# Graph attention and experts: one table row for x1 and x, V read per group, Sqrt for Ln and Exp, tanh weights, the Wo product last

## The edit

Nodes stores x1 + bo and x + beta as one row of a table `xx` and no longer stores V in the layout of the post stage. Post reads V, x1 and x per group; V comes straight from the K/V table, in one DMA for each head. The inverse square roots of post are Sqrt on ScalarE and reciprocal on VectorE in place of Ln and Exp. The weight of a token is sent to the experts as the difference of its two logits, and becomes 0.5 + 0.5 tanh(d / 2) there. The buffers of a group lie in the space of the weights of experts 4 to 7, which are loaded at the start of experts. The product with Wo comes late in TensorE's round, the message's copy late in ScalarE's, and the second half of the pipeline starts one to three rounds later.

```diff
             def store(t):
                 sp.wait_ge(xo_ok, t.n + 1)
-                sp.dma_start(rows(a["x1v"], t.n * P, P)[:, 0:D], xo[t.slot][:, 0, :]).then_inc(xo_out[t.slot], 16)
-                sp.dma_start(rows(a["xb"], t.n * P, P), xo[t.slot][:, 1, :]).then_inc(xo_out[t.slot], 16)
+                sp.dma_start(rows(a["xx"], t.n * P, P), xo[t.slot][:].rearrange("p k d -> p (k d)")).then_inc(xo_out[t.slot], 16)
                 sp.wait_ge(kv_ok, t.n + 1)
                 sp.dma_start(rows(a["kvtab"], t.n * P, P), kv[t.slot][:]).then_inc(kv_out[t.slot], 16)
-                for w in range(WPT):
-                    sp.dma_start(rows(a["x1v"], t.n * P, P)[:, D + w * HD:D + (w + 1) * HD].rearrange("(h n) d -> n h d", n=WIN),
-                                 kv[t.slot][w * WIN:(w + 1) * WIN, D:ROW].rearrange("n (h d) -> n h d", h=HEADS)).then_inc(kv_out[t.slot], 16)
...
-MIX_AT = turns_after(lambda i: LAST[i] + Y_LAG + 1)
-TURN_AT = turns_after(lambda i: MIX_AT[LAST[i]] + 2)
-CHOOSE_AT = tuple(TURN_AT[LAST[i]] + 2 for i in range(GROUPS))
+MIX_AT = turns_after(lambda i: LAST[i] + Y_LAG + 2)
+TURN_AT = turns_after(lambda i: MIX_AT[LAST[i]] + 3)
+CHOOSE_AT = tuple(TURN_AT[LAST[i]] + 3 for i in range(GROUPS))
...
-            def load_x1v(n):
-                wait(sp, y_ok, n - X1 + 1)
-                sp.dma_start(x1v[n % X1][:], rows(a["x1v"], n * P, P)).then_inc(x1v_in[n % X1], 16)
+            def load_own(i):
+                if i >= 2:
+                    sp.wait_ge(fix_ok, LAST[i - 2] + 1)
+                for h in range(HEADS):
+                    sp.dma_start(own[i % 2][h * WIN:(h + 1) * WIN, 0:SIZES[i], :].rearrange("n t (w d) -> n (t w) d", d=HD),
+                                 rows(a["kvtab"], FIRST[i] * P, SIZES[i] * P)[:, D + h * HD:D + (h + 1) * HD]
+                                 .rearrange("(w n) d -> n w d", n=WIN)).then_inc(own_in[i % 2], 16)
...
-            for n in range(GMAX):
-                load_sums(n)
-                if n < X1:
-                    load_x1v(n)
+            load_sums(0)
+            load_own(0)
+            load_x1(0)
+            for n in range(1, GMAX):
+                load_sums(n)
+            load_own(1)
+            load_x1(1)
+            load_xb(0)
+            load_xb(1)
...
             def mean_of(i):
                 v.wait_ge(y_ok, LAST[i] + 1)
-                link(v.tensor_scalar(mean1[:, span(i)], sum1[:, span(i)], 1.0 / D, None, ALU.mult))
+                v.tensor_scalar(mean1[:, span(i)], sum1[:, span(i)], 1.0 / D, None, ALU.mult)
+                v.wait_ge(sd1_ok, i + 1)
+                link(v.reciprocal(rs1[:, span(i)], sd1[:, span(i)]))
...
-                act.activation(l1[:, span(i)], ssq1[:, span(i)], ACT.Ln, bias=g.eps[:, 0:1], scale=float(D) ** -3).then_inc(l1_ok, 1)
-                act.wait_ge(l1_ok, i + 1)
-                act.activation(rs1[:, span(i)], l1[:, span(i)], ACT.Exp, scale=-0.5).then_inc(rs1_ok, 1)
+                act.activation(sd1[:, span(i)], ssq1[:, span(i)], ACT.Sqrt, bias=g.eps[:, 0:1], scale=float(D) ** -3).then_inc(sd1_ok, 1)
...
             for r in range(ROUNDS):
-                if 0 <= r - 1 < NT:
-                    mT_of(r - 1)
-                for n in due(TURN_AT, r - 1):
-                    xT_of(n)
-                if 0 <= r - Y_LAG < NT:
-                    ssq1_of(r - Y_LAG)
...
+                if 0 <= r - Y_LAG - 1 < NT:
+                    ssq1_of(r - Y_LAG - 1)
+                for n in due(MIX_AT, r - 1):
+                    ssq2_of(n)
...
+                for n in due(TURN_AT, r):
+                    xn_of(n)
+                if r < NT:
+                    mT_of(r)
                 for n in due(TURN_AT, r - 1):
                     xT_of(n)
...
-                if r % 7 == 4 and r // 7 < E - 2:
-                    load_w(act, a, g, r // 7)
+                if r % 9 == 4 and r // 9 < E // 2:
+                    load_w(act, a, g, r // 9)
...
             for r in range(ROUNDS):
+                if r < NT:
+                    turn_m(r)
+                for n in due(TURN_AT, r - 2):
+                    router(n)
                 if 0 <= r - 1 < NT:
                     out(r - 1)
                 for n in due(TURN_AT, r - 1):
-                    router(n)
-                for n in due(TURN_AT, r):
                     turn_x(n)
-                if r < NT:
-                    turn_m(r)
...
-            for e in (E - 2, E - 1):
+            for e in range(E // 2, E):
                 load_w(sp, a, g, e)
...
                 v.tensor_tensor(yb[t.par][:], py[:], b2[:, bass.ds(e * D, D)], ALU.add).then_inc(yb_ok, 1)
+                v.wait_ge(th_ok, t.n + 1)
+                v.tensor_scalar(share[t.par][:], th[b % 4][:], 0.5, 0.5, ALU.mult, ALU.add).then_inc(share_ok, 1)
+                v.wait_ge(share_ok, t.n + 1)
                 v.wait_ge(yb_ok, t.n + 1)
-                v.tensor_scalar(y[b][:], yb[t.par][:], line[b][:, 1:2], None, ALU.mult).then_inc(y_ok, 1)
+                v.tensor_scalar(y[b][:], yb[t.par][:], share[t.par][:, 0:1], None, ALU.mult).then_inc(y_ok, 1)
...
             def h_of(t):
                 b = t.par
+                act.wait_ge(to_ok, t.n + 1)
+                wait(act, y_ok, t.n - 3)
+                act.activation(th[t.slot % 4][:], line[t.slot][:, 1:2], ACT.Tanh, scale=0.5).then_inc(th_ok, 1)
                 for j in two:
```

More of the change, by code:

```diff
@@ L427, in _ @@
                 n = (NT + 3 - i) // 4
-                sp.wait_ge(xo_out[i], 32 * n)
-                sp.wait_ge(kv_out[i], (16 + 16 * WPT) * n)
+                sp.wait_ge(xo_out[i], 16 * n)
+                sp.wait_ge(kv_out[i], 16 * n)
                 sp.wait_ge(qo_out[i], 16 * n)
@@ L467, in keep @@
                 v.wait_ge(pkv_ok, t.n + 1)
-                wait(v, kv_out[b], t.turn * (16 + 16 * WPT))
+                wait(v, kv_out[b], t.turn * 16)
                 v.tensor_tensor(kv[b][:], pkv[p][:], g.ckv[:], ALU.add).then_inc(kv_ok, 1)
@@ L490, in keep @@
                 pool.sem_inc(xo_seen, 1)
-                wait(pool, xo_out[b], t.turn * 32)
+                wait(pool, xo_out[b], t.turn * 16)
                 pool.sem_inc(xo_seen, 1)
@@ L866, in post @@
     two, three = range(2), range(3)
-    X1 = 5
     st = [sb(f"st{i}", [P, GMAX, WPT, VW]) for i in two]
-    x1v = [sb(f"x1v{i}", [P, 2 * D]) for i in range(X1)]
-    xb = [sb(f"xb{i}", [P, GMAX, D]) for i in two]
     none = [sb(f"none{i}", [P, GMAX, WPT], I32) for i in two]
@@ L875, in post @@
     mT = [sb(f"mT{i}", [P, KD, P]) for i in two]
-    late = [w[:, e * KD * H:e * KD * H + GMAX * D].rearrange("p (t d) -> p t d", d=D) for w in (g.w1e, g.w2e) for e in (E - 2, E - 1)]
-    y = [sb("y0", [P, GMAX, D])] + late[0:2]
-    xn = late[2:4]
+    y = [sb(f"y{i}", [P, GMAX, D]) for i in three]
+    late1, late2 = (w[:, E // 2 * KD * H:] for w in (g.w1e, g.w2e))
+    x1, xb, own, xn = ([late[:, (2 * k + i) * GMAX * D:(2 * k + i + 1) * GMAX * D].rearrange("p (t d) -> p t d", d=D) for i in two]
+                       for late in (late1, late2) for k in two)
     xT = [sb(f"xT{i}", [P, KD, P]) for i in two]
     junk = [sb(f"junk{i}", [P, D]) for i in two]
-    sum1, ssq1, mean1, l1, rs1 = (sb(x, [P, NT]) for x in ("sum1", "ssq1", "mean1", "l1", "rs1"))
-    sum2, ssq2, la, lb, sx, dl, sd3, nms = (sb(x, [P, NT]) for x in ("sum2", "ssq2", "la", "lb", "sx", "dl", "sd3", "nms"))
-    dif, ex, ex1 = (sb(x, [P, NT]) for x in ("dif", "ex", "ex1"))
+    sum1, ssq1, mean1, sd1, rs1 = (sb(x, [P, NT]) for x in ("sum1", "ssq1", "mean1", "sd1", "rs1"))
+    sum2, ssq2, sa, sd2, sx, rs2, sd3, nms = (sb(x, [P, NT]) for x in ("sum2", "ssq2", "sa", "sd2", "sx", "rs2", "sd3", "nms"))
     lg, lg2, eq, key = (sb(x, [P, GMAX, E]) for x in ("lg", "lg2", "eq", "key"))
@@ L905, in post @@
     pin = ps("pin", [P, 4 * P])
-    st_in, xb_in, xn_out = ([sem(f"{x}{i}") for i in two] for x in ("st_in", "xb_in", "xn_out"))
-    x1v_in = [sem(f"x1v_in{i}") for i in range(X1)]
+    st_in, x1_in, xb_in, own_in, xn_out = ([sem(f"{x}{i}") for i in two] for x in ("st_in", "x1_in", "xb_in", "own_in", "xn_out"))
     x2_out = [sem(f"x2_out{i}") for i in three]
@@ L910, in post @@
     msg_ok, fix_ok, pm_ok, mT_ok, po_ok, y_ok, ssq1_ok = (sem(x) for x in ("msg_ok", "fix_ok", "pm_ok", "mT_ok", "po_ok", "y_ok", "ssq1_ok"))
-    l1_ok, rs1_ok, yg_ok, x2_ok, ssq2_ok, l2_ok, sx_ok = (sem(x) for x in ("l1_ok", "rs1_ok", "yg_ok", "x2_ok", "ssq2_ok", "l2_ok", "sx_ok"))
-    nms_ok, dl_ok, sd3_ok, xn_ok, px_ok, xT_ok, pl_ok = (sem(x) for x in ("nms_ok", "dl_ok", "sd3_ok", "xn_ok", "px_ok", "xT_ok", "pl_ok"))
-    lg_ok, dif_ok, ex_ok, both_ok, pin_ok, off_ok, ran_ok = (sem(x) for x in ("lg_ok", "dif_ok", "ex_ok", "both_ok", "pin_ok", "off_ok", "ran_ok"))
+    sd1_ok, yg_ok, x2_ok, ssq2_ok, sd2_ok = (sem(x) for x in ("sd1_ok", "yg_ok", "x2_ok", "ssq2_ok", "sd2_ok"))
+    nms_ok, xn_ok, px_ok, xT_ok, pl_ok = (sem(x) for x in ("nms_ok", "xn_ok", "px_ok", "xT_ok", "pl_ok"))
```

(93 more changed lines are left out.)

## What the kernel has to compute

```python
# N = 6250 nodes, 256 wide, 4 heads of 64; 100000 edges sorted by dst
x1 = layernorm(x); enh = x1 + 0.1 * query_emb
Q, K, V = enh @ Wq + bq, enh @ Wk + bk, enh @ Wv + bv        # N x 4 x 64
scores = (Q[dst] * (K[src] + 0.2 * rel_w[edge_type])).sum(-1) / 8
w = softmax of scores over the edges of one dst
agg = segment_sum(w * V[src], dst)
msgs = where(deg > 0, agg, V)
x = x + layernorm(msgs @ Wo + bo + x1) * gamma + beta        # this sum is called x2 in the kernel
xt = layernorm(x)
logits = xt @ Wr + br; weights = top 2 of softmax, normalised to sum 1
h = gelu((layernorm(xt) * ln_g[e] + ln_b[e]) @ W1[e] + b1[e])   # 8 experts, 256 -> 1024
y[e] = h @ W2[e] + b2[e]                                       # 1024 -> 256
out = x + the two chosen y, times their weights
```

## Where the time went without the edit

| | |
|---|---|
| time, median of 3 | 2758.99 us |
| the profiled execution, its time / its span | 2766.99 us / 2765.2 us |
| busy PE / DVE / ACT / POOL, share of the span | 77% / 56% / 44% / 53% |
| stretch 150 to 200 us (nodes): PE busy, granted clock, DMA share | 36.16 of 50 us, 0.93, 0.72 |
| stretch 1800 to 1900 us (post): PE busy, granted clock, DMA share | 71.52 of 100 us, 0.50, 0.35 |
| ScalarE table loads in post (lines 1161, 1163, 1175, 1178) | 30, of 1283 ns |
| PE L1461, stretch 1640 to 1970 us, idle for the gathers (experts_xs) | 38.6 us |

### Its profile

How to read it: one execution, slowest core, us unless ns; L and a number is a source line. 1 busy time by engine, 2 the same in 40 slices (tenths; PEclk the granted TensorE clock), 3 DMA queues, 4 the chain that set the end, 5 groups by cost and what they waited for, 6 DMA issues and landing times. The chain is left out here.

```text
span 2765.2 us, 80005 instructions
## 1 busy us (share of the span) xinstructions
PE 2139.0 (77%) x23420; PEld 1718.8 (62%) x23421; DVE 1556.6 (56%) x4507; ACT 1216.1 (44%) x4557; POOL 1475.6 (53%) x1414
## 2 busy tenths in 40 slices
PE   2877387777777777777777456674699999999997
PEld 1544265555556556556556335553698888888887
DVE  5333288888888888888888544443233333333332
ACT  0544255555555555555555345672233222333222
POOL 2322477777777777777777201235244444444443
PEclk7999699999999999999999865555899999999999
DMA  4777799999999999999999567841322222222221
GB/s 119 209 212 212 232 300 298 299 299 299 299 300 299 298 299 300 298 299 300 299 299 300 168 176 197 209 96 34 101 36 36 38 36 35 35 35 36 38 35 27
DMA packets 499686, 514.13 MB, mean 186 GB/s; under 512 B 139639, under 2 KB 418040, under 8 KB 499478
## 3 DMA queue, kind: packets, MB, share of 16 engines
q0 software_dynamic: 102208, 286.18, 35.1%
q1 hardware_dynamic: 389526, 214.50, 27.6%
q10 hardware_dynamic: 7872, 12.58, 1.3%
HBM read 406.00 MB, written 107.03 MB: 186 GB/s over the span
## 5 line engine op out<-in xcount | busy, mean ns | idle before, releaser
L643 POOL DMA_INDIRECT edges_kv<-kvtab,g_idx x980 | 938.7, 958 | 323.4 <-issue 297.7
L1450 ACT ACTIVATE experts_hT<-experts_ph,experts_gb 128x128 f32<-128x128 f32 x840 | 240.1, 368 | 563.3 <-PE experts_ph L1472 563.3
L1373 POOL DMA_INDIRECT out<-experts_y,experts_to x105 | 254.0, 2419 | 402.9 <-DVE experts_y L1416 395.2
L1472 PE MATMUL experts_ph<-experts_xT,experts_w1t 128*128 128x128 f32 x3360 | 395.8, 276 | 0.0
L1472 PEld LDWEIGHTS experts_ph<-experts_xT,experts_w1t 128*128 128x128 f32 x3360 | 387.2, 193 | 0.1
L713 ACT ACTIVATE edges_prT<-edges_ppT 128x512 f32<-128x512 f32 x245 | 146.3, 597 | 540.4 <-PE edges_ppT L788 540.4
L1483 PE MATMUL experts_py<-g_w2e,experts_hT 128*128 x1680 | 380.1, 379 | 0.8 <-issue 0.8
L753 PE MATMUL edges_prel<-edges_oh,g_relp 64*128 64x256 bf16 x1470 | 124.3, 274 | 301.4 <-DVE edges_oh L657 301.4
L721 ACT ACTIVATE edges_pr<-edges_psc,edges_nm 128x128 f32<-128x128 f32 x980 | 347.0, 366 | 7.0 <-DVE edges_nm L666 6.9
L1483 PEld LDWEIGHTS experts_py<-g_w2e,experts_hT 128*128 128x128 f32 x1680 | 311.2, 190 | 39.1 <-issue 1.2
L693 DVE TENSOR_TENSOR edges_kT<-edges_pk,edges_rt 128x512 f32<-128x512 f32 x490 | 315.9, 686 | 23.8 <-PE edges_pk L766 8.3
(11 more groups left out here) (206 smaller groups left out, 2885.1 us busy)
## 6 DMA issues: line engine op xcount, KB each, us to landing
edges_q<-qtab SPq DMA_DIRECT2D x980, 64.0 KB
acctab<-edges_acc SPq DMA_DIRECT2D x245, 130.0 KB
edges_dt<-dts SPq DMA_DIRECT2D x245, 64.0 KB
edges_kv<-kvtab,g_idx POOLq DMA_INDIRECT x980
kvtab<-nodes_kv SPq DMA_DIRECT2D x49, 256.0 KB, 2.3
qtab<-nodes_qo SPq DMA_DIRECT2D x49, 256.0 KB, 2.4
post_x1v<-x1v SPq DMA_DIRECT2D x49, 256.0 KB
post_st<-acctab SPq DMA_DIRECT2D x196, 32.5 KB
```

Source lines behind the costliest of these rows:

```text
L643: pool.indirect_dma_start(out=kv[n % 8][:, i, :], out_offset=None, in_=a["kvtab"], in_offset=bass.IndirectOffsetOnAxis(ap=g.idx[:, 4 * n + ...
L1373: pool.indirect_dma_start(out=a["out"], out_offset=bass.IndirectOffsetOnAxis(ap=to[t.slot][:, 0:1], axis=0), in_=y[t.slot][:], in_offset=N ...
L1450: last = act.activation(hT[b][:, m, :], ph[b][j][:, m % 4, :], ACT.Gelu, bias=gb[t.slot][:, 2 * KD + m:2 * KD + m + 1])
L1472: last = nc.tensor.matmul(ph[b][j][:, m % 4, :], w1t[b][:, c * H + m * P:c * H + (m + 1) * P], xT[b][:, c, :], start=(c == 0), stop=(c == ...
```

## Timing with the edit

Change in run time: -3.6%.

The changed kernel takes 2659.07 us (median of 4 runs, 2655.8 to 2667.58) against 2760.64 us for the kernel before (median of 4, 2755.95 to 2763.53): the ratio is 0.9638, 95% interval 0.9612 to 0.9665, or 102 us less.

| stretch | before, us | after, us | difference |
|---|---|---|---|
| start to the first gather of edges (setup, nodes) | 309.5 | 248.0 | -61.5 |
| edges, to the last sum | 1255.7 | 1256.0 | +0.3 |
| post, to the first gather of experts | 374.8 | 314.1 | -60.7 |
| experts | 825.3 | 839.7 | +14.4 |
| whole span | 2765.2 | 2657.7 | -107.5 |

What follows compares the result with a forecast made beforehand. The prediction took SyncE's issuing to bound nodes, and table loads and TensorE's waits for the message's copy to lengthen post. Its terms, 49 + 48 - 14 - 22 = 61 us saved, gave 2698 us, range 2655 to 2738 us.

Steps and rivals of the forecast that it cites:

- SyncE's issuing in nodes: Nodes: nine issues of about 0.55 us set 4.91 us a tile; four leave TensorE the limit at 3.9 us, saving 49 us.
- the table loads in post: Post, group ends: with Sqrt alone ScalarE's tables stay, and eight groups give back some 4.1 us each, 33 us.
- the Wo product late in the round: Post, ordinary round: TensorE waits 0.85 us for the message's copy; the new order removes perhaps 0.3 us net, 15 us.
- three more rounds at the end: Post, end of the stage: the later steps add three rounds, costing about 6 us.
- 8 us until the first message: Post, start: the first round waits for the V rows of a whole group, estimated to cost 8 us.
- TensorE's clock stays at 0.50 in post: Post, TensorE: the granted clock remains at 0.50 after the change; no separate saving given.
- two more late experts: Experts, start: four late experts are loaded where two were, and GpSimd waits for all; about 15 us more.
- the share: Experts: a token's share adds a small VectorE operation before GpSimd's add, about 0.07 us for each of 105 tiles, 7 us.
- The strongest case against it: Experts: tanh and gelu share no table; one of two 1.28 us loads exposed per tile costs 134 us, giving 2832 us; doubted.

## Afterwards

### Why the prediction was right, and where its terms were off

The prediction was 2698 us, 61 us less, with a range from 2655 to 2738 us. The measured 2659 us lies 4 us above the lower end of that range: the direction, SyncE's issuing in nodes and the table loads in post were right, and the gain, 102 us, was undersized. In the profiles, the nodes stage gave 61.5 us, the post stage 60.7 us, and the experts stage cost 14.4 us.

**The main cause is what SyncE's queue was made to do, in two stages, and ScalarE's table loads in one.** About 60 us come from issuing four DMAs for a tile in nodes where it was nine; 33 us from the table loads of Ln and Exp that Sqrt does away with in post; and some 28 us from no longer holding SyncE's queue once for each tile in post, a figure measured with Ln, Exp and the old order in place. About 14 us are given back in experts.

1. *Nodes: SyncE's nine issues set the pace; with four, TensorE would set it, at 3.9 us a tile in place of 4.91 us, and 49 us were to be had.* Right as a mechanism. Cut into nine issues again with the same bytes, the changed kernel took 2746 us and a tile 4.94 us, with a nodes stage 80.7 us longer; with the old V bytes added in a single issue it took 2663 us and a tile 3.44 us, against 3.43 us for the changed kernel. So the issues were the limit, not the 128 KB or their 256 B packets. The size was off in two places that partly cancel, which is luck. The 4.91 us were read in one place, and over all 49 loads of x a tile took 4.57 us, from which 3.9 us a tile would have saved only 33 us. And a tile now takes 3.43 us, not 3.9 us: that figure rested on TensorE's 3.55 us of busy time a tile, which held stretches at the lower clock. After the change TensorE is busy 85.7 of 100 us in this stage at a granted clock of 1.00, 2.94 us a tile, where it was busy 74.7 us at 0.93 before. The stage got 61.5 us shorter: 54.5 us between the first and the last load of x, 6.0 us after it and 1.0 us ahead of it.

2. *Post: with Sqrt alone the table loads go, 33 us.* Right. With Ln and Exp put back alone the kernel took 2692 us, 33 us more by the medians, and its post stage 33.4 us more. The kernel before makes 32 loads of 1283 ns in this stage (the profile before the change counts only the 30 of them after 1640 us), the changed one a single load. The Trainium skill ("ScalarE: Activation LUTs", section "Table sets: the hidden batching unit") has a set with both exp and ln, by which Ln followed by Exp would need one load. The trace disagrees: each of the two lines of a pair loads a table for each of the eight groups. The Trainium skill's section "What ACT_TABLE_LOAD costs" on the same page puts the load at about 1283 ns, which the trace shows too, and adds about 1380 ns of drain for each switch. The trace of the kernel before shows no such drain: a load that started at 1809.04 us was followed by its activation at 1810.33 us, 1.29 us later, and the next load started 0.02 us after that activation. With Ln and Exp put back ScalarE stood idle 0.1 to 0.6 us in all before the eight loads of each line, and the stage paid 33.4 us for 32 loads, 1.04 us each.

3. *Post: the Wo product late in the round saves 0.3 us in each of 49 rounds, 15 us, and three more rounds at the end cost 6 us.* The first term was wrong in what it is worth. With the old order and distances put back alone the kernel took 2658 us, the same. The wait that the new order takes away is there, 37.1 us of it in the rounds of that kernel, and a round at a granted clock of 1.00 takes 3.11 us in the old order and 2.53 us in the new one. But VectorE then waits for the sums of the next groups, 70.6 us in place of 53.6 us, and TensorE for the message in its stead, so that the rounds win only 8.3 us in all, and the later steps lose 8.8 us at the end. The term counted a wait inside a round and not what the next group waits for.

4. *The step that was missing: what SyncE's queue waits for in post.* The prediction counted the reads by group as a cost only: 8 us until the first message, for which no row was given. It was 2.0 us (24.2 us from the last sum before, 26.3 us after). It put what the old loads made the queue wait for at nothing. A load of x1 and V for each tile waited until VectorE had freed its buffer, 90.6 us in total in that queue, and the loads of the sums stood behind it: in one group of the kernel before the last of them was issued at 1755.6 us, when VectorE had been waiting since 1752.0 us. With Ln, Exp and the old order back and the loads still by group, the kernel took 2696 us; with the same wait put into SyncE's queue once a round, and nothing else, 2724 us, and its post stage 375.0 us, beside 374.8 us before the change. That the two agree so closely is partly luck, since V is still read by group there. What the wait would cost with Sqrt and the new order no run shows. The changed kernel's queue is still held, 33.9 us in front of the stores of x2 and 35.1 us in front of those of the normalised rows, with loads of sums behind them.

5. *TensorE's clock stays at 0.50 in post.* It didn't. Over the rounds the mean granted clock was 0.60 before and 0.75 after; with the wait put back into SyncE's queue it was 0.60, and without it 0.72. A round of the kernel before takes 4.96 us at 0.50 (1.2 GHz) and 3.11 us at 1.00 (2.4 GHz), so the 28 us of the queue hold slower rounds besides longer waits for the sums; no run separates the two.

6. *Experts: 15 us for two more late experts, 7 us for the share.* Both were too high, by 4 us each. GpSimd's fourth gather, which waits for all weights, starts 37.8 us after the first one where it was 26.75 us: 11.1 us, as SyncE issues the last of eight weight loads 15.4 us after the first, where it issued the last of four 3.9 us after the first. From there to the end the stage takes 801.9 us where it took 798.5: 3.4 us, 0.03 us a tile. The added VectorE operation takes 0.14 us and runs between the sum of a tile and its scaling; the scaling now starts 0.53 us after the start of the sum, where it started after 0.46 us. That is the 0.07 us a tile of the forecast, of which the stage took up less than half; no run has the share alone, so that these 3.4 us are its cost is argued and not shown.

7. *The strongest case against it: tanh and gelu in different tables, 134 us.* It didn't come about. ScalarE loads a table for tanh and one for gelu at the start of the stage and none in the 105 tiles that follow, each of which has both functions:

```profile
L1443 ACT ACTIVATE experts_th<-experts_line x105: 203/218/220, 1817.2 to 2630.3; 128x1 f32<-128x1 f32 x105
```

This is the row of the changed kernel's tanh operations (ns minimum, median and maximum, first and last start). They take 0.22 us each.

### What to carry to other kernels

Read the DMA-issuing queue like an engine: count its issues for a tile (about 0.55 us each here) and look at what it waits for, since whatever stands behind a waiting load in that queue is late too. Merging loads is worth most where the queue has no idle time between issues, and a load that waits for a buffer should not stand ahead of one that is needed at the next group's start. A wait inside a loop of several engines is worth only what the whole stage gains without it: here a round got 0.58 us shorter at the same clock and the stage gained nothing, while VectorE waited longer for the next group's sums and three rounds were added at the end.

### What the runs showed of the hardware that was not expected

- TensorE's granted clock in the nodes stage: before, it fell to 0.50 (1.2 GHz) seven times for 3.4 us each between 118 and 241 us, with TensorE busy 74.7 of the 100 us from 100 us on; with the shorter tiles it stayed at 1.00 (2.4 GHz) from 62.3 to 239.8 us, busy 85.7 of the same 100 us. With nine issues again the falls came back (0.90 between 100 and 200 us). So the stage gained twice: its tiles were issued faster, and its products ran at the higher level throughout.
- The 16 DMA engines moved 290 GB/s at a share of 0.96 in the nodes stage of the changed kernel with the V bytes added in one issue, where the kernel before, with all its waits for DMA, moved 210 GB/s at 0.72. A wait that ends with a DMA's landing doesn't show that the DMA engines are full: these DMAs had been issued late.
